# Attention turns written out over three PSUM banks, edge blocks loaded four at a time, x stored early

### What is the reference?

```python
xn = layernorm(x)
# gnn: degree-normalised sum over the edges, then a 256x256 weight
gnn = a*xn + (1-a)*(segment_sum((xn @ W.T)[src] * dinv[src]*dinv[dst], dst) + b)
# mix: linear attention, 8 heads; k and v normalised per head
k, v = ln(k), ln(v);  kv = einsum('bhnd,bhne->bhde', k, v) / N
h   = gelu((q @ kv + xn) @ w1 + b1);  mix = h @ w2 + b2 + xn
x   = x + gnn + mix
# ffn: 8 experts of three 256x256 layers, relu and batch norm, weighted by a softmax router
y   = layernorm(x)
out = x + sum_e w_e(y) * (relu(bn(relu(bn(y @ W1_e)) @ W2_e)) @ Wo_e + bo_e)
```

### What does the change do?

The edge blocks are loaded with up to four in flight. The stores of the normalised rows and the copy of x are issued ahead of the counts. The attention turns are written out without a loop, over three PSUM banks and three buffers; TensorE transposes a tile straight from `xn`, without the copy on ScalarE, and the store of the transposed tile moves to the SyncE queue. The aggregations stand in other turns, tile 3's second half and tile 4 move into the first phase, and the flag test stands behind two gathered tiles (GpSimd) and in turn 16 (TensorE, VectorE), with the waits for the copy and the stores inside its branch. The order check and the batch-norm scales move behind the table on VectorE, and the load of the edge list is two transfers.

```diff
-KV_PEEL, KV_BODY, KV_LOOP = 4, 8, 2
-UNIT_TURNS = (2, 6)
+UNIT_TURNS = {3: (0, 0), 7: (0, 1), 10: (1, 0), 14: (1, 1), 17: (2, 0), 20: (2, 1), 24: (3, 0)}
+HOT_TURNS = {1: (0, 0), 2: (0, 1), 5: (1, 0), 9: (1, 1), 12: (2, 0), 16: (2, 1), 19: (3, 0), 22: (3, 1)}
+EVAC_TURNS = {9: 0, 16: 1, 22: 2}
+CHECK_TURN = 16
+KVB = 3
...
-        KVP = [B[2], B[3]]
+        KVP = [B[2], B[3], B[5]]
... SyncE
-            sp.dma_start(edg[:, :, :], e3).then_inc(S["edges_in"], 16)
+            for r in (slice(0, 120), slice(120, EP)):
+                sp.dma_start(edg[r, :, :], e3[r, :, :]).then_inc(S["edges_in"], 16)
...
+            for i in range(4):
+                sp.wait_ge(S["xn_ready"], 7 * i + 7)
+                sp.dma_start(self_d.rearrange("(t p) d -> p t d", p=P)[:, 7 * i:7 * i + 7, :],
+                             xn[:, 7 * i:7 * i + 7, :]).then_inc(S["own_out"], 16)
+                if i == 0:
+                    sp.dma_start(xc_d.rearrange("(a b) d -> a (b d)", a=64),
+                                 x_d.rearrange("(a b) d -> a (b d)", a=64)).then_inc(S["xc_out"], 16)
             sp.wait_ge(S["cnt_sb"], 1)
...
+            def load_window(t):
+                after(sp, f"win_in{t % 4}", t // 4 * 16)
+                v = sp.value_load(starts[0:1, t:t + 1], min_val=0, max_val=E - WIN)
+                sp.dma_start(win[:, t, :, :].rearrange("p s two -> p (s two)"),
+                             ef[ds(v * 2, 2 * WIN)].rearrange("(p k) -> p k", p=128)).then_inc(S[f"win_in{t % 4}"], 16)
             sp.wait_ge(S["starts_sb"], 1)
-            with sp.Fori(0, NT) as t:
-                v = sp.value_load(starts[0:1, ds(t, 1)], min_val=0, max_val=E - WIN)
-                sp.dma_start(win[:, ds(t, 1), :, :].rearrange("p o s two -> p o (s two)"),
-                             ef[ds(v * 2, 2 * WIN)].rearrange("(p o k) -> p o k", p=128, o=1))\
-                    .then_inc(S["win_in"], 16)
-                sp.wait_ge(S["win_in"], (t + 1) * 16)
-                settle(sp)
-            for i in range(4):
-                sp.wait_ge(S["xn_ready"], 7 * i + 7)
-                sp.dma_start(self_d...)          # as above, with the copy of x behind the four
+            for t in range(4):
+                load_window(t)
+            for t in range(NT):
+                sp.wait_ge(S["xT_lo"], t + 1)
+                sp.dma_start(xnT_d[t, :, :], xT[:, t % XT, :, :, :].rearrange("p h c n -> p (h c n)").bitcast(f32))\
+                    .then_inc(S[f"xT_out{t % XT}"], 16)
+                if t + 4 < NT:
+                    load_window(t + 4)
... GpSimd
-            for t in range(TG):
+            for t in range(2):
                 tile_gathers(t)
-            pool.wait_ge(S["own_out"], 16 * 4)
-            pool.wait_ge(S["xc_out"], 16)
             pool.wait_ge(S["flag_sb"], 1)
             needed = pool.value_load(flag[0:1, 0:1], min_val=0, max_val=1)
             with pool.If(needed > 0):
+                pool.wait_ge(S["own_out"], 16 * 4)
+                pool.wait_ge(S["xc_out"], 16)
...
-            for t in range(TG, NT):
+            for t in range(2, NT):
                 tile_gathers(t)
... ScalarE
-            def kv_copy(t, k):
-                after(act, "tr_ps", t - 1)
-                act.activation(T["xc"][:, k % 2:k % 2 + 1, :], xn[:, ds(t, 1), :], ACT.Copy).then_inc(S["xc_ready"], 1)
...
+            for t in range(NT + 2):
+                if t < NT:
+                    kv_high(t)
+                if t >= 2:
+                    kv_deviation(t - 2)
+                if t in EVAC_TURNS:
+                    agg_low(EVAC_TURNS[t])
+                if 1 <= t <= NT:
+                    kv_square(t - 1)
... VectorE
+            for t in range(NT + 3):
+                if 2 <= t < NT + 2:
+                    kv_squares(t - 2)
+                if t < NT:
+                    kv_low(t)
+                if t >= 3:
+                    v_add(t - 3)
+                if t in HOT_TURNS:
+                    one_hot(*HOT_TURNS[t])
+                if t in EVAC_TURNS:
+                    agg_sum(EVAC_TURNS[t], ags[:, EVAC_TURNS[t], :])
+                if 2 <= t < NT + 2:
+                    kv_norm(t - 2)
+                if t == CHECK_TURN:
+                    check_flag()
... TensorE
             def kv_project(t):
                 pe.wait_ge(S["xT_lo"], t + 1)
-                after(pe, "kn_ready", t - 1)
+                after(pe, "kn_ready", t - (KVB - 1))
...
+            kv_transpose(0)
+            for t in range(NT + 3):
+                if 1 <= t <= NT:
+                    kv_project(t - 1)
+                if t + 1 < NT:
+                    kv_transpose(t + 1)
+                if t >= 3:
+                    kv_sum(t - 3)
+                if t in UNIT_TURNS:
+                    agg(*UNIT_TURNS[t])
+                if t == CHECK_TURN:
+                    check_flag()
...
-            agg(KV_LOOP + 1, 0)
-            agg(KV_LOOP + 1, 1)
... TensorE, first phase
             agg_transpose(0, 0)
             mlp(0)
-            agg(TG, 0)
             for t in range(TG):
                 project(0, t)
+                if t == 1:
+                    agg(TG - 1, 1)
                 if t < TG - 1:
                     agg_transpose(0, t + 1)
-                if t == 0:
-                    agg(TG, 1)
             for t in range(TG):
                 x2_transpose(0, t)
+                if t == 0:
+                    agg(TG, 0)
             layer1(0, 0)
             route(0)
+            agg(TG, 1)
```

More of the change, by code:

```diff
@@ L148, in pair_buf @@
             return G[:P, i // US, i % US:i % US + 2, :].rearrange("p m (h d) -> p m h d", h=2)
+        starts = sb("starts", [1, NT], i32, pro)
+        stbc = sb("stbc", [128, NT], f32, pro)
+        iotaP = sb("iotaP", [128, P], f32, pro)
         fb_e = sb("fb_e", [EP, 2], i32, pro)
@@ L512, in _, with kv_high @@
             act.activation(onesr[:, :], T["one33"][:, :], ACT.Copy).then_inc(S["wrest_hi"], 1)
-            def kv_copy(t, k):
-                after(act, "tr_ps", t - 1)
-                act.activation(T["xc"][:, k % 2:k % 2 + 1, :], xn[:, ds(t, 1), :], ACT.Copy).then_inc(S["xc_ready"], 1)
-            def kv_high(t, k, i):
+            def kv_high(t):
                 act.wait_ge(S["tr_ps"], t + 1)
                 after(act, "kv_ps", t - (XT - 1))
-                after(act, f"xT_out{k}", i * 16)
-                act.activation(xT[:, k, 0, :, :], TRP[k % 2][:, 0:2 * P].rearrange("p (c n) -> p c n", c=2), ACT.Copy)\
+                after(act, f"xT_out{t % XT}", t // XT * 16)
+                act.activation(xT[:, t % XT, 0, :, :], TRP[t % 2][:, 0:2 * P].rearrange("p (c n) -> p c n", c=2), ACT.Copy)\
@@ L536, in kv_deviation @@
             def kv_deviation(t):
                 act.wait_ge(S["s2_ready"], t + 1)
[L538 to L551, removed]
+                after(act, "kn_ready", t - 1)
@@ L553, in agg_low @@
+                act.activation(T["s2"][:, t % 2, 1, :], T["s2"][:, t % 2, 0, :], ACT.Sqrt, bias=epsc[:P, :],
+                               scale=1.0 / HC).then_inc(S["sd_ready"], 1)
             def agg_low(t):
@@ L666, in _ @@
                 norm(0, t)
+                if t == 2:
+                    agg_low(TG - 1)
+                    agg_high(0, 3)
                 load_weights(t + 3)
@@ L680, in _ @@
             softmax(0)
+            agg_low(TG)
             weights_high(7)
@@ L863, in _ @@
                 table_low(pair)
+            dve.wait_ge(S["nxt_in"], 16)
+            link(dve.memset(viol[:, :], 0.0))
+            dve.tensor_tensor(viol[:, 0:EC - 1], edg[:, 0:EC - 1, 1], edg[:, 1:EC, 1], ALU.is_gt)
+            link(dve.tensor_tensor(viol[0:EP - 1, EC - 1:EC], edg[0:EP - 1, EC - 1, 1:2], T["nxt"][0:EP - 1, 1:2],
+                                   ALU.is_gt))
+            dve.reduce_sum(T["vs"][:, 0:1], viol[:, :], axis=AX).then_inc(S["vs_ready"], 1)
             dve.wait_ge(S["wrest_hi"], 4)
@@ L872, in _, with kv_low @@
             dve.tensor_scalar(flag[:, :], MSC[0:1, M_FL:M_FL + 1], 0.5, None, ALU.is_gt).then_inc(S["flag_sb"], 1)
-            def kv_low(t, k):
+            def kv_low(t):
+                k = t % XT
                 dve.wait_ge(S["xT_hi"], t + 1)
@@ L881, in kv_squares, with kv_norm @@
                 dve.wait_ge(S["sq_ready"], t + 1)
-                dve.reduce_sum(T["s2"][:, 0, :], T["sq"][:, :].rearrange("p (h d) -> p h d", d=HC), axis=AX)\
+                after(dve, "sd_ready", t - 1)
+                dve.reduce_sum(T["s2"][:, t % 2, 0, :], T["sq"][:, :].rearrange("p (h d) -> p h d", d=HC), axis=AX)\
                     .then_inc(S["s2_ready"], 1)
-            def kv_norm(t, k):
+            def kv_norm(t):
                 dve.wait_ge(S["sd_ready"], t + 1)
-                dve.reciprocal(T["s2"][:, 1, :], T["s2"][:, 1, :]).then_inc(S["dve_loop_link"], 1)
-                after(dve, "kv_sum", t - 1)
-                after(dve, "v_added", t - 1)
```

(202 more changed lines are left out.)

70 lines of the change are left out of this document (15 added, 55 removed).

### What does the profiler show before the change?

One profiled execution on the slowest core, in us unless ns is written; L12 is line 12 of the kernel. 1 busy time (PEld: TensorE's weight loads), 2 busy tenths in 40 slices (PEclk: granted clock), 3 DMA queues, 4 the chain that ended last, 5 costly groups with the idle time before them and its releaser, 6 DMA issues.

```text
span 882.0 us, 14341 instructions
## 1 busy us (share of the span) xinstructions
PE 780.3 (88%) x4518; PEld 699.5 (79%) x4518; DVE 525.5 (60%) x1148; ACT 434.6 (49%) x718; POOL 490.8 (56%) x492
## 2 busy tenths in 40 slices
PE   1653999935589999999999999999999999998996
PEld 1542777725478999899989998999899999987995
DVE  5997678723665566565645664656556655664453
ACT  2516445403465545554546455555555555454562
POOL 3106566617726777777767777677767766400000
PEclk9999999967679999999999999999999999999998
DMA  9206556778723333433343334333433333200000
GB/s 223 85 3 190 149 158 177 210 265 277 252 93 104 107 117 117 142 107 107 103 140 116 106 106 150 111 106 99 145 114 105 109 104 101 77 1 21 1 1 21
DMA packets 53545, 104.07 MB, mean 118 GB/s; under 512 B 13803, under 2 KB 36811, under 8 KB 53320
## 3 DMA queue, kind: packets, MB, share of 16 engines
q0 software_dynamic: 22624, 61.96, 24.0%
q1 hardware_dynamic: 25848, 29.78, 11.4%
q10 hardware_dynamic: 5040, 11.93, 3.8%
HBM read 87.55 MB, written 19.29 MB: 121 GB/s over the span
## 4 chain that ended last, share of the span: by engine, by line
PE 72%; DMA 9%; DVE 6%; issue 6%; SPq 3%; POOL 3%; ACT 1%; DVEq 0%; POOLq 0%; ACTq 0%
PE bank L1332 10%; DMA win<-edges_in 8%; PE bank L1437 6%; PE bank L1438 6%; PE bank L1439 6%; PE bank L1405 5%; PE bank L1419 5%; PE bank L1406 5%; PE bank L1407 5%; PE bank L1425 5%; PE bank L1420 5%; POOL G L423 3%; PE bank L1520 2%; SPq L309 2%; PE bank L1496 1%
## 5 line engine op out<-in xcount | busy, mean ns | idle before, releaser
L423 POOL DMA_INDIRECT G<-table_d,win x448 | 469.5, 1048 | 217.1 <-issue 154.0
L603 ACT ACTIVATE t<-bank,bnbi,bnsc 128x448 f32<-128x448 f32 x224 | 156.2, 723 | 157.2 <-PE bank L1407 78.0
L1055 DVE TENSOR_TENSOR h<-t,h 128x896 fp32r<-128x896 f32 x112 | 121.7, 1092 | 176.4 <-ACT h L613 175.8
L613 ACT ACTIVATE h<-t 128x896 fp32r<-128x896 f32 x112 | 105.6, 950 | 67.3 <-PE bank L1439 67.1
L1332 PE MATMUL bank<-G,oh 128*112 128x512 f16 x448 | 116.9, 406 | 20.3 <-DMA G<-table_d,win 20.3
L1437 PE MATMUL bank<-whi,h 128*112 128x256 f32 x448 | 128.9, 288 | 3.8 <-DVE acc L1153 3.8
L1438 PE MATMUL bank<-wlo,h 128*112 128x256 f32 x448 | 127.7, 285 | 0.0
L1439 PE MATMUL bank<-whi,h 128*112 128x256 f32 x448 | 127.5, 285 | 0.0
L1332 PEld LDWEIGHTS bank<-G,oh 128*112 128x112 f16 x448 | 101.0, 283 | 25.5 <-DMA G<-table_d,win 21.4
L1405 PE MATMUL bank<-x2T,whi 128*128 128x448 f32 x224 | 89.9, 401 | 0.9 <-DVE x2T L1089 0.9
L1153 DVE SCALAR_TENSOR_TENSOR acc<-bank,wn,acc 112x256 f32<-112x256 f32 x196 | 81.6, 476 | 7.4 <-PE bank L1439 7.4
(11 more groups left out here) (225 smaller groups left out, 1324.0 us busy)
## 6 DMA issues: line engine op xcount, KB each, us to landing
G<-table_d,win POOLq DMA_INDIRECT x448
xnT_d<-xT ACTq DMA_DIRECT2D x28, 224.0 KB, 2.4
xg<-xnT_d SPq DMA_DIRECT2D x7, 896.0 KB, 5.4
wraw<-wffn_in ACTq DMA_DIRECT2D x7, 768.0 KB, 6.2
x_all<-x_in SPq DMA_DIRECT2D x4, 784.0 KB, 15.0
self_d<-xn SPq DMA_DIRECT2D x4, 784.0 KB, 13.5
xc_d<-x_in SPq DMA_DIRECT2D x1, 3136.0 KB, 22.9
bs<-xc_d SPq DMA_DIRECT2D x28, 112.0 KB
```

What stands on the lines that cost most here:

```text
L423: pool.indirect_dma_start(G[:, u, s, :], None, table_d, bass.IndirectOffsetOnAxis(ap=win[:, t, u * US + s, 0:1], axis=0),).then_inc(S[f"ga ...
L603: act.activation(buf[:, c, :], banks[c][:, 0:GN], ACT.Relu, bias=bnbi[:, l, e, c:c + 1], scale=bnsc[:, l, e, c:c + 1]).then_inc(S[name + " ...
L1055: dve.tensor_tensor(hi[:, 1, :, :], buf[:, :, :], hi[:, 0, :, :].bitcast(f32), ALU.subtract)\
```

### How fast was the old version?

| what | before |
|---|---|
| median of 3 runs | 879.66 us (876.41 to 882.82) |
| the profiled execution, its own time / its span | 883.76 us / 882.0 us |
| granted clock of TensorE, mean | 0.962 |
| PE, busy | 780.3 us (88%) |
| DVE, busy | 525.5 us (60%) |
| POOL, busy | 490.8 us (56%) |
| ACT, busy | 434.6 us (49%) |
| chain that ended last | PE 72%, DMA 9%, DVE 6%, issue 6%, SPq 3%, POOL 3% |
| of it the edge blocks, `DMA win<-edges_in` | 8% |

### What did the forecast say?

TensorE was taken to bound the kernel once the expert loop runs, so its start counted: 21 us earlier there and 3 us off the counting path make 24 us, forecast 855 us, range 841 to 868.

### Did it help?

New time over old: 0.9881, so faster.

| what | before | after |
|---|---|---|
| median (lowest to highest) | 881.24 us (876.41 to 882.93, 4 runs) | 870.24 us (869.55 to 872.47, 4 runs) |
| ratio, 95% interval | | 0.9881 (0.9849 to 0.9914) |
| the profiled execution, its own time / its span | 883.76 / 882.0 us | 870.84 / 869.1 us |

The change takes 11.0 us off the median, 1.2%. The two spans differ by 12.9 us, and the lead of the kernel after (how much earlier than before an instruction starts) can be followed along the time axis: it is 22.8 us at one point, and 9.3 us of it are lost again.

A forecast was written before the change was run, and what follows sets the result against it.

The forecast's parts named there:

- The expert loop begins at about 225 us, and 3 us come off the counting path, 24 us in all: Prologue and first phase: loop starts near 225 us instead of 245.92, 21 us, plus 3 us of flag and scale arithmetic.
- the first projection was put at 195 us: First phase: attention weights end near 184 us, then some 11 us of mixer input load and first layer.
- GpSimd's wait of 16.10 us for the late copy and stores is what stands before the loop: GpSimd queue before tile 4's gathers: stands 16.10 us until 194.42; issuing copy and stores early removes this.
- The later aggregations may give back 2 to 5 us, and once the loop runs TensorE alone bounds the kernel: Loop start: tile 4's second half waits for tile 3's sum, 2 to 5 us; TensorE bounds the unchanged loop.
- the 11.1 us that the prediction reckoned with: GpSimd's gathers: time claimed for gathering one half tile, 11.1 us.
- The total: Whole kernel: forecast of 855 us, 24 us faster; over 1% faster was given 0.88.
- A third PSUM bank and one ScalarE copy less buy a few us at most: Attention turns: TensorE already busy 39.70 of 40 us between 110 and 150 us, so a few us at most.
- The rival, that the early copy and stores hold the counts back and the kernel ends slower: Prologue: sharing a queue with the counts holds the first gather back by 36 us, giving 892 us; slower 0.04.

### Why was the prediction wrong?

The change was forecast at 855 us, 24 us faster; it took 870.24, 11.0 us faster. The direction and the first half of the sum held, the second half did not.

**The main cause of the outcome.** The copy of x and the stores of the normalised rows were issued behind 28 serial edge-block loads and ran when the first phase needed the DMA engines. Issuing only these early, with all else as before, took 17.4 us off (865.57 against 883.0 us); some 2 us of it may be TensorE's clock, which in the traced execution rose sooner and shortened the attention turns from 88.81 to 86.75 us. The rest of the change brings the first expert layer forward by some 6 us more (223.09 in place of 229.47), and then its order of the aggregations loses 9.3 us of the lead inside the first group. With that order put back and all else of the change kept, the kernel took 863.41 us, 6.8 us less than the whole change and only 2.2 us less than with the early copy and stores alone.

**The expert loop begins at about 225 us, and 3 us come off the counting path, 24 us in all**: the first expert layer started at 223.09, a lead of 22.8 us, and the first turn's projection 3.3 us earlier (77.59 against 80.88). This part of the sum was right in size, and so were its steps: the first projection was put at 195 us and started at 196.04.

**GpSimd's wait of 16.10 us for the late copy and stores is what stands before the loop**: right that the late copy does, wrong on the way. With that wait removed alone, the kernel took 877.67 against 881.99 us, 4.3 us less. The loads of the mixer's input and of the base rows are issued behind the same copy, so the first phase still began at 205.72 us. Only with the copy itself early did it begin at 194.07, and with the whole change at 188.37. The chain of waits had named GpSimd because its branch ended last; a second branch of nearly the same length lay under it.

**The later aggregations may give back 2 to 5 us, and once the loop runs TensorE alone bounds the kernel**: this is the step that failed. The measured loss is 9.3 us, from 22.8 us of lead at the first layer to 13.5 at the second group, and the forecast of 855 us left even the 2 to 5 out. Part of it is the moved work: tile 4's second half is summed for 3.3 us between router and loop, and the loop's first transposes wait 2.08 us for the result; expert 1 starts 4.4 us later behind expert 0 than before. The other 4.9 us are lost over the following six experts, where the chain of waits runs over GpSimd's gathers until 304.33: GpSimd and not TensorE bounds this stretch, and TensorE waits 4.1 us for gathers. GpSimd had stood 34.76 us with nothing to fill, since tile 3's last buffer was released only among the projections. From 233.22 on it gathers without a wait for a buffer, 12.0 us for a half tile (six from 233.22 to 305.3), and TensorE asks for one every 11.5 us (a group takes 91.9 us, from 326.3 to 418.2, and has eight), so it makes up nothing of the late start there. Over the whole kernel a half tile takes (474.8 + 137.6) x 8 / 448 = 10.9 us, near the 11.1 us that the prediction reckoned with; what it lacked was how little that leaves to catch up. That the order did this, and not the expert weights, is shown by the kernel with the old order: its lead was 21.2 us at the first layer and 21.9 at the second group, and TensorE did not wait for a gather in between. A dip of the granted clock that only the new order has (0.51 from 237 to 240 us) is worth at most 1.5 of the 4.4 us.

**The total** did not follow from its own terms: 879.66 less 24 is 855.7, and the 2 to 5 us that the text itself held against it were never taken off. With them the forecast would have been 858 to 861 us, still too low by the mis-sized term. The rest lies in the starting point: the execution of before from whose trace the steps were read took 883.76 us, 4.1 above the 879.66 that 24 was taken from. From 883.76, less the 22.8 us and plus the 9.3, come 870.3 us; the profiled execution of the kernel after took 870.84.

**A third PSUM bank and one ScalarE copy less buy a few us at most**: held. With only copy and stores early, and the clock rising about as long after their start, the old turns took 86.75 us with six aggregations; the new ones took 88.7 with seven, and one costs 1.8 us. In the new order of the turns, going back to two banks cost 4.8 us, 4.6 of them a wait of TensorE for the normalised k and v.

**The rival, that the early copy and stores hold the counts back and the kernel ends slower**: it did not happen. Issued early, the copy landed in 20.3 us and the stores in 13.3, and with the early stores alone the first projection started at 80.92 us against 80.88.

### What carries over to other kernels?

A bulk copy that nothing needs soon belongs into the first idle stretch of the DMA queues; behind a serial chain of small loads it comes when gathers and inputs need the engines, and the loads that the program issues only behind it come late too. Before a wait is priced from the chain, look for the second branch that hangs on the same release: taking away the named wait alone gave 4.3 of 17.4 us. And when work is moved out of the way of a phase, ask which buffer it releases: a gather engine that is no faster than its consumer (12.0 us for a half tile against 11.5) cannot make up what it lost while its buffers were held.

### What did the runs show of the hardware?

In the first turns TensorE stays at the lower level of its clock although it is busy throughout. Stretches of the kernel after (busy us of PE with its instructions first, the granted clock third from the end):

```profile
84.00:88.00 4.00, 4.00 (x11) 2.43 (x10) 2.42 (x6) 1.15 (x3) 3.09 (x4) 0.50 0.60 169
...
96.00:100.00 4.00, 4.00 (x24) 2.91 (x22) 3.70 (x10) 1.74 (x5) 3.09 (x4) 1.00 0.54 149
```

TensorE had done next to nothing from 60 to 70 us (0.18 us busy); at 0.50, the level of 1.2 GHz, it issues 11 matmuls in 4 us, and at 1.00, that of 2.4 GHz, 24. The kernel before shows the same pace in its first turns, but its clock column does not:

```profile
84.00:88.00 4.00, 4.00 (x11) 2.43 (x10) 1.93 (x4) 1.45 (x4) 2.88 (x4) 1.00 0.53 163
```

Eleven matmuls in 4 us are the pace of 0.50, so the 1.00 in this row is not the clock that TensorE had. Two equal matmuls in a row tell it more plainly: here they start 0.43 us apart, and in the kernel with GpSimd's wait alone removed, at the same time and in the same turns, 0.23 us (timelines of TensorE, before first):

```profile
86.03 0.63 PE L1302 MATMUL bank<-wkv,xT 128*112 128x512 f32 x1
86.46 0.63 PE L1303 MATMUL bank<-wkv,xT 128*112 128x512 f32 x1
```

```profile
85.49 0.39 PE L1304 MATMUL bank<-wkv,xT 128*112 128x512 f32 x1
85.72 0.39 PE L1305 MATMUL bank<-wkv,xT 128*112 128x512 f32 x1
```

Where the column and the pace of equal matmuls differ, the pace is to be believed. It matters for comparisons: the old turns took 83.64 us in that kernel, where the faster pace came at 85 us, 86.75 with copy and stores early, where it came at 94, and 88.81 in the kernel before, where it came at 98. What sets that moment no run here shows.
